# A sparse-expert layer's outputs kept on chip: row exchange by masks, and a combine from rounded high and low parts

## The edit

The outputs no longer go through DRAM. The experts are taken in another order (`place_of`, `place`), and in the odd group of a pair the two batches change places within an expert's rows. So each row of an even group and the same row of the odd group belong to different batches. ScalarE writes the even group's rows out of PSUM, times a mask of ones and zeros for each batch; VectorE adds the odd group's rows, times the other mask (`y_even`, `y_odd`). The result `yf` holds a full slot tile of both batches.

The combine works on parts of type float32r: GpSimd splits `yf` into a rounded high part and the rest (`split_y`), ScalarE copies the transposed combine weights twice (rounded and full), GpSimd subtracts the two (`low_parts`). Per block of 128 tokens TensorE multiplies the high weights by both parts of the outputs (384 columns) and the low weights by the high part (192 columns), for two slot tiles in a row into one PSUM bank; VectorE adds the two halves of the bank to the result in two instructions. A step of the loop combines half a unit pair: 4 blocks of tokens, two slot tiles. LAG is 4, and the transposes run two steps ahead of it.

```diff
-    YR = 3
-    YB = 3
-    PB = 6
+    YR = 4
+    CR = 4
+    SPARE = 528
+    PB = 3
...
+        high0 = ExitStack()
+        ech0 = sb("ech0", [P, KT, NS], F32R, high0)
+        high0.close()
         ec0 = sb("ec0", [P, KT, NS])
...
-        ct = sb("ct", [P, 2, KT, P])
+        low0 = ExitStack()
+        ctl0 = sb("ctl0", [P, 2, KT, P], F32R, low0)
+        low0.close()
+        ctf = sb("ctf", [P, 2, KT, P])
...
+        yh = sb("yh", [P, YR, NB, 2 * D], F32R)
-        ys_dram = nc.dram_tensor("ys_dram", [NG, P, D], F32, kind="Internal").ap()
...
-        LAG = 5
+        LAG = 4
...
+        def unit(w):
+
+            tp, b, j = w // 4, w // 2 % 2, w % 2
+            return 2 * tp + j, b
+
+        def high_turned(t, b):
+
+            return (ech1 if b else ech0)[:, :, t * P:(t + 1) * P]
+
+        def low_turned(w):
+
+            return (ctl0 if w % CR < 2 else ctl1)[:, w % 2]
+
+        def full_turned(w):
+
+            if w % CR < 2:
+                return ctf[:, w % 2]
+            half = ST // 2
+            return xs[:, w % 2 * half:(w % 2 + 1) * half, :].rearrange("p a (c q) -> p (a c) q", q=P)
+
+        def place_of(g, j):
+
+            return (g // 2) * 2 * GE + 2 * j + g % 2
...
-                sp.wait_ge(m["y_ready"], g + 1)
+                sp.wait_ge(m["y_filled"], g + 1)
...
-            for g in range(NG):
-
-                t = g // 2
-                if g + PB < NG:
-                    choose(g + PB)
-                pool.wait_ge(ys_stored[g % YB], 16 * (g // YB + 1))
-                if t >= YR and g % 2 == 0:
-                    pool.wait_ge(m["yp_filled"], NT // 2 * (t - YR + 1))
-                rows = slice((g % 2) * GE * NP, (g % 2 + 1) * GE * NP)
-                y4 = ys_dram[g].rearrange("(j b s) d -> b j s d", b=NB, s=NP)
-                for b in range(NB):
-                    nc.gpsimd.dma_start(ys[rows, t % YR, b, :], y4[b]).then_inc(ys_loaded[t % YR], 16)
+            def low_parts(w):
+                t, b = unit(w)
+                pool.wait_ge(m["cT_copied"], w + 1)
+                nc.gpsimd.tensor_tensor(low_turned(w), full_turned(w), high_turned(t, b).bitcast(F32), ALU.subtract
+                                        ).then_inc(m["ct_lo"], 1)
+
+            def split_y(t):
+                pool.wait_ge(m["y_ready"], 2 * t + 2)
+                if t >= YR:
+                    pool.wait_ge(m["yp_filled"], NT * ((t - YR) // 2 + 1))
+                y = yh[:, t % YR, :, :]
+                link(nc.gpsimd.tensor_copy(y[:, :, 0:D], yf[:]))
+                nc.gpsimd.tensor_tensor(y[:, :, D:2 * D], yf[:], y[:, :, 0:D].bitcast(F32), ALU.subtract
+                                        ).then_inc(m["y_split"], 1)
+
+            for s in range(NG + LAG - 2):
+                if s >= LAG - 2:
+                    low_parts(s - LAG + 2)
+                if s + PB < NG:
+                    choose(s + PB)
+                if s < NG and s % 2:
+                    split_y(s // 2)
...
+            def paired(table, c, i):
+
+                if i < KT:
+                    return table[:, c]
+                ap = table[:, c.start + NP:c.stop]
+                return bass.AP(ap.tensor, ap.offset, ap=[list(ap.ap[0]), [2 * NP, 512 // (2 * NP)], [-NP, 2], [1, NP]])
...
-                    mm(d, xHt[:, 0, :], phAh[:, c], start=True, stop=False)
+                    mm(d, xHt[:, 0, :], paired(phAh, c, i), start=True, stop=False)
...
-                                  xsT[:, half, GE * g + j, :, :].rearrange("d b s -> d (b s)"),
+                                  xsT[:, half, place_of(g, j), :, :].rearrange("d b s -> d (b s)"),
...
-            def combine_T(u):
-
-                t, b = divmod(u, NB)
-                if u < NB:
-                    pe.wait_ge(m["c_normed_a"], (KT, KT + KT // 2)[b])
-                if u == 1:
+            def combine_T(w):
+
+                t, b = unit(w)
+                if w == 0:
+                    pe.wait_ge(m["c_normed_a"], KT)
+                    pe.wait_ge(m["xsT_ready"], NB * PAIRS)
+                if w == 2:
+                    pe.wait_ge(m["c_normed_a"], KT + KT // 2)
                     pe.wait_ge(m["c_normed_v"], KT // 2)
-                if u >= 1:
-                    pe.wait_ge(m["cT_copied"], u)
-                else:
-                    pe.wait_ge(m["xsT_ready"], NB * PAIRS)
+                if w >= 1:
+                    pe.wait_ge(m["cT_copied"], w)
                 for k in range(KT):
                     last = nc.tensor.transpose(bank(3 + k // 4)[:, (k % 4) * P:(k % 4 + 1) * P],
                                                ec(b * KT + k)[:, t * P:(t + 1) * P], ident[:])
                 last.then_inc(m["cT_filled"], 1)
 
-            def combine(u):
-                t, b = divmod(u, NB)
-                pe.wait_ge(m["cT_copied"], u + 1)
-                pe.wait_ge(ys_loaded[t % YR], 16 * 2 * NB * (t // YR + 1))
-                for k in range(0, KT, 2):
-                    q = (u * KT + k) // 2
+            def combine(h):
+                tp, b, late_half = h // 4, h // 2 % 2, h % 2
+                pe.wait_ge(m["ct_lo"], 2 * (h // 2) + 2)
+                pe.wait_ge(m["y_split"], 2 * tp + 2)
+                for kk in range(KT // 2):
+                    q, k = h * KT // 2 + kk, late_half * KT // 2 + kk
                     if q >= 3:
                         pe.wait_ge(m["yp_taken"], q - 2)
-                    for h in range(2):
-                        last = mm(bank(5 + q % 3)[:, h * D:(h + 1) * D], ct[:, u % 2, k + h, :], ys[:, t % YR, b, :],
-                                  start=True, stop=True)
+                    d = bank(5 + q % 3)
+                    for t in (2 * tp, 2 * tp + 1):
+                        mm(d[:, 0:2 * D], high_turned(t, b)[:, k, :], yh[:, t % YR, b, :],
+                           start=(t == 2 * tp), stop=False, skip_group_check=True)
+                    for t in (2 * tp, 2 * tp + 1):
+                        last = mm(d[:, 0:D], low_turned(2 * (h // 2) + t % 2)[:, k, :], yh[:, t % YR, b, 0:D],
+                                  start=False, stop=(t == 2 * tp + 1), skip_group_check=True)
                     last.then_inc(m["yp_filled"], 1)
...
-                if LAG - 1 <= s < NG + LAG - 1:
-                    combine_T(s - LAG + 1)
+                if LAG - 2 <= s < NG + LAG - 2:
+                    combine_T(s - LAG + 2)
...
-            def c_turn(u):
-                act.wait_ge(m["cT_filled"], u + 1)
-                if u >= 2:
-                    act.wait_ge(m["yp_filled"], KT // 2 * (u - 1))
-                sc.copy(ct[:, u % 2].rearrange("p k c -> p (k c)"), bank(3, 2)).then_inc(m["cT_copied"], 1)
+            def c_turn(w):
+                t, b = unit(w)
+                act.wait_ge(m["cT_filled"], w + 1)
+                turned = bank(3, 2).rearrange("p (k c) -> p k c", c=P)
+                sc.copy(high_turned(t, b), turned)
+                if w >= CR:
+                    act.wait_ge(m["yp_filled"], KT * ((w - CR) // 2 + 1))
+                sc.copy(full_turned(w), turned).then_inc(m["cT_copied"], 1)
+
+            def y_even(g):
+                t = g // 2
+                act.wait_ge(m["y_filled"], g + 1)
+                if t >= 1:
+                    act.wait_ge(m["y_split"], t)
+                for b in range(NB):
+                    last = sc.activation(yf[:, b, :], bank(2)[:, 0:D], ACT.Copy, scale=halves[:, b:b + 1])
+                last.then_inc(m["y_ready"], 1)
 
             gelus(0)
             for j in range(2, PAIRS):
@@ -1552,14 +1620,13 @@
             for s in range(NG + LAG):
                 if s + 1 < NG:
                     gelus(s + 1)
-                if LAG - 1 <= s < NG + LAG - 1:
-                    c_turn(s - LAG + 1)
-                if s < NG:
-
-                    act.wait_ge(m["y_ready"], s + 1)
-                    sc.dma_start(ys_dram[s], ysb[:, s % YB, :]).then_inc(ys_stored[s % YB], 16)
-                if s < KT // 2:
-                    c_norm(KT + s)
+                if LAG - 2 <= s < NG + LAG - 2:
+                    c_turn(s - LAG + 2)
+                if s < NG and s % 2 == 0:
+                    y_even(s)
+                if s < KT // 4:
+                    c_norm(KT + 2 * s)
+                    c_norm(KT + 2 * s + 1)
             store_half(act, 1)
...
-                e = slice(2 * EPT * j, 2 * EPT * (j + 1))
-                shape = [P, 2, 2 * EPT, NP]
-                src = bank(4 + j).rearrange("d (h e s) -> d h e s", h=2, s=NP)
-                dst = xsT[:, :, e, b, :]
-                link(v.tensor_tensor(dst, src, bc(lnT[:, 0:2, e].unsqueeze(3), shape), ALU.mult))
-                v.tensor_tensor(dst, dst, bc(lnT[:, 2:4, e].unsqueeze(3), shape), ALU.add).then_inc(m["xsT_ready"], 1)
+                e = 2 * EPT * j
+                src = bank(4 + j).rearrange("d (h e x s) -> d h e x s", h=2, x=2, s=NP)
+                for x in range(2):
+                    mine = slice(e + (x ^ b), e + 2 * EPT, 2)
```

(101 more changed lines are left out.)

## What the kernel has to compute

```python
logits = jnp.einsum('bmd,npd->bmnp', x, phi_n)
D = jax.nn.softmax(logits, axis=1)
C = jax.nn.softmax(logits.reshape(bsz, m, n * p), axis=-1)
Xs = jnp.einsum('bmd,bmnp->bnpd', x, D)
hdn = _layernorm(Xs, ln_g[:, None, :], ln_b[:, None, :])
hdn = jnp.einsum('bnpd,ndh->bnph', hdn, w1) + b1[:, None, :]
hdn = _gelu(hdn)                      # exact
Ys = jnp.einsum('bnph,nhd->bnpd', hdn, w2) + b2[:, None, :]
Ys = Ys.reshape(bsz, n * p, d)
Y = jnp.einsum('bsd,bms->bmd', Ys, C) # h = h + Y
```

## Where the time went without the edit

| | |
|---|---|
| time, median of 3 runs | 435.57 us (433.95 to 436.12) |
| span of the profiled execution | 431.8 us |
| TensorE busy / weight loads | 414.8 us (96%) / 346.6 us (80%) |
| VectorE, ScalarE, GpSimd busy | 309.5, 233.2, 148.1 us |
| granted TensorE clock | 0.999 of full speed |
| weights of the experts | 32 transfers of 1,152 KB, median 17.8 and 18.1 us from issue to landing |
| outputs of the experts to DRAM and back | 16 of 96 KB (8.6 us) and 32 of 48 KB (7.2 us) |

### Profiler output for the unedited kernel

How to read it: one execution, slowest core, us unless ns; L and a number is a source line. 1 busy time by engine, 2 the same in 40 slices (tenths; PEclk the granted TensorE clock), 3 DMA queues, 4 the chain that set the end, 5 groups by cost and what they waited for, 6 DMA issues and landing times.

```text
span 431.8 us, 8404 instructions
## 1 busy us (share of the span) xinstructions
PE 414.8 (96%) x3106; PEld 346.6 (80%) x3106; DVE 309.5 (72%) x777; ACT 233.2 (54%) x426; POOL 148.1 (34%) x243
## 2 busy tenths in 40 slices
PE   7899999999999999999999999999999799999995
PEld 5577766888899899888888888899956678878895
DVE  6799864885799888888889887687664435435464
ACT  5687744898455557744234767988854221212220
POOL 5886110764313923200023940044623222211300
PEclk9999999999999999999999999999999999999999
DMA  3226201201000000000000140009279999999305
GB/s 103 61 66 231 74 2 23 88 2 30 2 0 2 0 2 2 2 0 2 2 1 2 38 183 1 2 14 420 114 272 407 367 361 382 372 385 374 111 11 147
DMA packets 14232, 50.24 MB, mean 116 GB/s; under 512 B 3504, under 2 KB 8240, under 8 KB 9968
## 3 DMA queue, kind: packets, MB, share of 16 engines
q1 hardware_dynamic: 7584, 43.21, 26.8%
q0 software_dynamic: 2912, 3.96, 3.2%
q10 hardware_dynamic: 3696, 2.54, 1.9%
HBM read 46.53 MB, written 3.15 MB: 115 GB/s over the span
## 4 chain that ended last, share of the span: by engine, by line
PE 77%; DMA 10%; POOL 4%; DVE 4%; ACT 2%; issue 2%; SPq 0%; POOLq 0%; ACTq 0%; DVEq 0%
PE ps L1039 8%; PE ps L1202 8%; DMA w1r<-in_p_w 6%; PE ps L976 5%; PE ps L955 3%; PE ps L1143 3%; PE ps L980 3%; PE ps L744 2%; PE ps L645 2%; PE ps L1189 2%; PE ps L1019 2%; PE ps L1172 2%; DMA ys<-ys_dram 2%; DMA ys_dram<-ysb 2%; PE ps L1020 2%
## 5 line engine op out<-in xcount | busy, mean ns | idle before, releaser
L1202 PE MATMUL ps<-ys,ct 128*128 128x192 f32 x256 | 45.2, 330 | 1.6 <-DMA ys<-ys_dram 1.6
L2043 DVE TENSOR_TENSOR res<-ps,res 128x384 f32<-128x384 f32 x64 | 35.7, 558 | 15.1 <-PE ps L1202 10.6
L1202 PEld LDWEIGHTS ps<-ys,ct 128*128 128x128 f32 x256 | 41.2, 190 | 5.0 <-issue 4.7
L633 POOL DMA_DIRECT2D ys<-ys_dram x32 | 19.9, 626 | 67.9 <-DMA ys_dram<-ysb 66.7
L524 POOL TENSOR_SCALAR ve<-mv 128x1 f32<-128x1 f32 x32 | 11.9, 373 | 83.2 <-DVE mv L1882 53.3
L1541 ACT ACTIVATE hs<-ps 128x384 f32<-128x384 f32 x16 | 7.8, 490 | 56.8 <-PE ps L1143 56.8
L1425 ACT CAST et<-ps 128x512 fp32r<-128x512 f32 x32 | 17.2, 590 | 34.9 <-PE ps L955 34.9
L2034 DVE COPY ysb<-ps 128x192 f32<-128x192 f32 x16 | 5.7, 357 | 37.5 <-PE ps L1172 37.5
L1417 ACT ACTIVATE zz<-zz,nmx 128x1024 f32<-128x1024 f32 x16 | 18.4, 1153 | 19.5 <-DVE nmx L1858 19.5
L1897 DVE CUSTOM_DVE_ANT_0 ec<-ps,zero 128x1024 f32<-128x1024 f32 x16 | 19.5, 1222 | 9.2 <-PE ps L1023 9.2
L976 PE MATMUL ps<-V,et 128*128 128x384 f32 x128 | 25.2, 339 | 0.4 <-ACT et L1425 0.4
(11 more groups left out here) (314 smaller groups left out, 1229.0 us busy)
## 6 DMA issues: line engine op xcount, KB each, us to landing
w1r<-in_p_w SPq DMA_DIRECT2D x16, 1152.0 KB, 17.8
w2r<-in_p_w SPq DMA_DIRECT2D x16, 1152.0 KB, 18.1
ys_dram<-ysb ACTq DMA_DIRECT2D x16, 96.0 KB, 8.6
ys<-ys_dram POOLq DMA_DIRECT2D x32, 48.0 KB, 7.2
phT<-in_p_phi SPq DMA_DIRECT2D x1, 1024.0 KB, 4.9
wT<-in_p_qkv SPq DMA_DIRECT2D x1, 774.0 KB
out<-res SPq DMA_DIRECT2D x3, 192.0 KB, 3.4
out<-res ACTq DMA_DIRECT2D x3, 192.0 KB, 3.9
```

Source lines behind the costliest of these rows:

```text
L633: nc.gpsimd.dma_start(ys[rows, t % YR, b, :], y4[b]).then_inc(ys_loaded[t % YR], 16)
L1202: last = mm(bank(5 + q % 3)[:, h * D:(h + 1) * D], ct[:, u % 2, k + h, :], ys[:, t % YR, b, :], start=True, stop=True)
L2043: v.tensor_tensor(res[:, i:i + 2, :], bank(5 + q % 3)[:, 0:2 * D].rearrange("p (h d) -> p h d", h=2), res[:, i:i + 2, :], ALU.add).then_in ...
```

## On the chip

Change in run time: +1.4%.

The kernel with the change takes 441.11 us (median of 5 runs, 440.84 to 442.38), the kernel before 434.54 us beside it: a ratio over the runs of 1.0143, 95% interval 1.011 to 1.0176 (the two medians alone give 1.0151). It is slower by 6.6 us, a small loss, but clear of the noise. The profiled executions spanned 439.3 and 431.8 us.

What follows compares the result with a forecast made beforehand. TensorE was taken to set the expert loop's pace, the combine (45.2 us) its largest part. The terms -4.9 + 3.5 + 4 + 1.5 were summed to about +2 to +4 us: forecast 438 us, range 431 to 444.

Steps and rivals of the forecast that it cites:

- Taking the way through DRAM out: Expert loop: TensorE waited only 1.6 us for the outputs' way through DRAM, so removing it gives little by itself.
- The faster products: Combine: 128 float32r pairs at 0.327 us replace 128 products at 0.353 us; about 42 us instead of 45.2, 3.3 us less.
- VectorE's additions: Half units: eight 192-column additions (2.9 us), slower than four of 0.56 us, as slow as TensorE's 2.6 us; 1 to 2 us lost.
- The longer way to each combine: ScalarE's copies, GpSimd's subtraction and split: about 3.5 us lost at the start, 4 us behind the last group, hidden mid-loop.
- The sum: Whole kernel: -4.9 + 3.5 + 4 + 1.5, given as about +2 to +4 us; slower had chance 0.51.
- The strongest way to the other side: Combine: float32r products at 0.25 us a pair and waits mostly hidden, about 429 us; chance of faster 0.27.

## Review

### Why the prediction was right on the direction, and wrong on the size of its terms

The direction and the range (431 to 444 us, 438 forecast) hold, with 441.11 us measured; two of the terms were far off, one loss was not seen, and that the forecast came within 3.1 us is partly luck, as the misses lie on both sides.

The main cause of the slowdown is the order in which VectorE takes a bank of PSUM apart. Each bank now holds two halves that are added by two instructions, and between them the program put the first addition of the next bank, which has to wait for that bank's products. TensorE has three banks for the four groups of products of each half unit (8 pairs of products, the combine of one step). So the first bank came free too late for the fourth group: in the loop a half unit took 2.86 us instead of 2.47 us, and there are 16 of them. With the two additions of a bank put side by side, and nothing else changed, the kernel took 434.77 us instead of 441.11, the time of the kernel before (ratio 0.9997, interval 0.9965 to 1.0029). About 1 us of these 6.3 us goes with a higher granted clock (a mean of 0.999 or more in seven of those ten runs, at most 0.996 in all five of the whole change), and some 5 us are the order's. The loss hardly shows as a longer step (6.79 us against 6.69 before); it is a gain that did not arrive.

- Taking the way through DRAM out was said to give little by itself: the trace before has only 1.6 us of waiting for it. No run tried this part alone, so it stays argued.
- The faster products, forecast at 0.327 us a pair instead of 0.353 us and 3.3 us of gain: under-sized. Where no bank is waited for, a half unit of 8 pairs takes 2.47 us (0.309 us a pair) against 2.80 us before. Eleven such half units alone gain 3.6 us; in the tail, where most units of before took 2.60 us, the gain is smaller. In the kernel as changed, the wait for the bank eats the gain of the loop: 2.86 us.
- VectorE's additions, forecast at 1 to 2 us: this step failed, with some 5 us shown (6.3 us with the clock). The prediction compared sums, 2.9 us of additions against 2.6 us of products, and took a small loss from that. In the steady loop the additions themselves are quick enough: put side by side, the same eight instructions (2.72 us) hold TensorE up nowhere there. What cost time was when a bank is handed back, not how long the additions take. Only at the end, where half units follow back to back, is the comparison of sums borne out: with the banks handed back early the last 16 additions took 5.34 us and the chain of waits goes through them.
- The longer way to each combine, forecast at 3.5 us at the start and 4 us in the tail, hidden in the middle: the place was right, the size too large. At the start TensorE waited 0.78 and 0.99 us ahead of two groups of transposes and 0.49 us ahead of the first combine, in the tail 0.86 us for the last split of the outputs and 1.79 us for the last subtraction, 4.9 us in all. Without the second copy and without GpSimd's subtraction of the weights, a kernel that leaves the low part of the weights out of the result, the time was 436.57 us, 4.5 us less, and the steady step kept its length.
- Not foreseen: the loop began 2.0 us later. VectorE's subtraction of 128 x 1,024, 1.22 us by itself, took 3.41 us when it began 0.03 us behind one of GpSimd's, and the exponentials and products behind it came later. Moved ahead, so that they no longer overlap, the loop began at 314.6 us instead of 316.2, and the kernel took 438.54 us, 2.6 us less, of which about 1.1 us in the profiled execution are a higher clock in the tail.
- The sum: its terms, -4.9 + 3.5 + 4 and 1 to 2, give +3.6 to +4.6 us and not +2 to +4, and the forecast of 438 us is 2.4 us above the 435.57 us of before.

The Trainium skill's page "SBUF — State Buffer", section "SBUF: two separate sides", says that VectorE with two inputs in SBUF and GpSimd take a shared port in turn, for a whole instruction, and that the later one waits. The trace agrees: 3.41 us are the 2.3 us that GpSimd's instruction still ran, and 1.1 us for VectorE's own work.

The strongest way to the other side, about 429 us, asked for products at 0.25 us a pair and mostly hidden waits. Its own numbers don't give 429: 128 times 0.10 us and the 1.6 us wait would lead from 435.6 to about 421 us with all waits hidden. The products don't run at that price (0.309 us). That the kernel with the banks handed back early and no low weights took 429.23 us is chance, and its result lacks the low part. What the runs do show is three losses, whose removal one by one saved 6.3, 4.5 and 2.6 us (about 1 us of the first and of the last goes with the clock). Together they are larger than the 6.6 us of the slowdown, and hide a gain; but the 4.5 us are the price of making the low part itself. All three removed at once was not run.

### What to carry to other kernels

Where TensorE cycles through a few PSUM banks, look at the instruction that frees a bank and at everything ahead of it in its engine's program: an addition that waits for the next bank, put ahead of it, ties the release to a product that is not done yet. Comparing the sums of both engines doesn't show this; the chain of waits does, as a short piece of VectorE in the middle of products. And where VectorE and GpSimd both work on operands in SBUF, small shifts in time can decide which one waits, and for what. Here VectorE's subtraction went from 0.24 us ahead of GpSimd's to 0.03 us behind it; the scaling ahead of it, split in two instructions each, took 0.26 us longer by the timelines.

### What the hardware showed that was not expected

A wait of TensorE on the critical path cost more than its length in some executions. After the 1.79 us of idle time in the tail of the kernel as changed, the granted clock was 0.59 of full speed for 4 us, and product groups took about 1.06 us instead of 0.57 until 432 us. With VectorE's two subtractions moved ahead the same wait of 1.79 us was followed by the full clock (first line below). With VectorE's additions side by side the wait, there 2.18 us, was followed by the full clock too, but the clock had dropped earlier, ahead of the loop (the other two lines), as the windows view shows (stretch, its length, busy time of TensorE, its weight loads, VectorE, ScalarE and GpSimd, then the granted clock, DMA share, GB/s):

```profile
425.00:430.00 5.00, 3.17 (x20) 3.00 (x20) 2.73 (x10) 0.00 (x0) 1.64 (x1) 1.00 0.39 101
...
306.00:308.40 2.40, 1.00 (x5) 0.71 (x5) 1.39 (x4) 2.40 (x5) 0.35 (x2) 0.91 0.03 12
308.40:310.00 1.60, 1.60 (x5) 1.60 (x6) 0.00 (x0) 1.60 (x3) 0.00 (x0) 0.50 0.00 0
```

There TensorE had been busy for 1.00 of 2.40 us ahead of the loop, then ran at half speed (1.2 GHz) and began the loop at 317.6 us instead of 316.2. Which of the waits draws the lower clock was not settled: the kernel as changed had the same pause ahead of the loop at the full clock.
